# A new order of the split work in the prefix, and feed-forward weights kept in PSUM until both parts are made

**Trace summary.** The page is one execution under the profiler, slowest core; times in us unless marked ns, Lnnn a source line. Parts: engine busy times, 40 slices in busy tenths (PEclk is TensorE's granted clock), DMA queues, the critical chain, the costliest instruction groups (busy, mean ns, idle before and its releaser), DMA issues.

```text
span 366.1 us, 5190 instructions; the slowest of 8 cores (364.5 to 366.1 us)
## 1 busy us (share of the span) xinstructions
PE 353.5 (97%) x1744; PEld 298.5 (82%) x1744; DVE 269.0 (73%) x450; ACT 187.2 (51%) x320; POOL 252.9 (69%) x206
## 2 busy tenths in 40 slices
PE   7898999999999999999999999999999999999995
PEld 5687888888778878888888888888898888888884
DVE  5888768877879993987566466536969997889812
ACT  4555646556567866867545564454655324231310
POOL 1456867788888874966643765564368999999950
PEclk9999999999999999989999999999999999999999
DMA  7994000001000440742053434499537899798503
GB/s 178 288 326 150 2 2 0 0 2 57 2 1 0 81 121 0 195 152 65 23 144 88 115 57 88 135 184 210 105 74 155 186 246 180 188 157 196 59 0 115
DMA packets 23641, 39.60 MB, mean 108 GB/s; under 512 B 3136, under 2 KB 5952, under 8 KB 23616
## 3 DMA queue, kind: packets, MB, share of 16 engines
q1 hardware_dynamic: 23616, 39.28, 45.2%
HBM read 38.22 MB, written 1.05 MB: 107 GB/s over the span
## 4 chain that ended last, share of the span: by engine, by line
PE 80%; DVE 7%; POOL 5%; issue 2%; DMA 2%; ACT 2%; SPq 1%; DVEq 0%; POOLq 0%
PE bank_st L194 13%; PE bank_st L196 13%; PE bank_st L195 13%; PE bank_tr L719 4%; PE bank_k L194 4%; PE bank_k L196 4%; PE bank_k L195 4%; PE bank_v L196 3%; PE bank_v L194 3%; PE bank_v L195 3%; PE bank_tr L194 3%; PE bank_tr L195 3%; PE bank_tr L196 3%; POOL arena L1519 2%; DMA arena<-in_x 2%
## 5 line engine op out<-in xcount | busy, mean ns | idle before, releaser
L1482 POOL TENSOR_TENSOR w_ring_r<-w_ring,w_ring_r 128x512 fp32r<-128x512 f32 (+1 forms) x67 | 91.1, 1373 | 39.4 <-ACT w_ring_r L1259 39.0
L1519 POOL TENSOR_TENSOR arena<-arena,k_decay 128x512 f32<-128x512 f32 (+3 forms) x52 | 54.4, 1072 | 11.3 <-PE bank_st L196 10.5
L1259 ACT CAST w_ring_r<-w_ring 128x512 fp32r<-128x512 f32 (+1 forms) x71 | 41.9, 607 | 39.1 <-DVE w_ring L1087 36.9
L1083 DVE SCALAR_TENSOR_TENSOR w_ring<-arena,w_ring 128x512 f32<-128x512 int32 x26 | 36.1, 1389 | 0.0
L1294 ACT CAST arena_r<-arena 128x1024 fp32r<-128x1024 f32 (+6 forms) x30 | 25.7, 869 | 17.8 <-POOL arena L1519 17.8
L194 PE MATMUL bank_st<-xt_own_r,w_ring_r 128*128 128x512 f32 (+1 forms) x96 | 34.5, 359 | 0.0
L195 PE MATMUL bank_st<-xt_own_r,w_ring_r 128*128 128x512 f32 (+1 forms) x96 | 34.2, 356 | 0.0
L196 PE MATMUL bank_st<-xt_own_r,w_ring_r 128*128 128x512 f32 (+1 forms) x96 | 34.1, 356 | 0.0
L1005 DVE TENSOR_TENSOR arena_r<-arena,arena_r 128x1024 fp32r<-128x1024 f32 (+6 forms) x30 | 32.8, 1118 | 0.8 <-ACT arena_r L1294 0.7
L1501 POOL TENSOR_TENSOR arena<-arena,rot 128x384 f32<-128x384 f32 (+1 forms) x16 | 22.6, 1415 | 13.2 <-DVE arena_r L1005 12.7
L1533 POOL TENSOR_TENSOR rot<-rot,arena 128x512 f32<-128x512 f32 x16 | 20.7, 1295 | 13.9 <-ACT rot L1311 13.9
(11 more groups left out here) (175 smaller groups left out, 1016.0 us busy)
## 6 DMA issues: line engine op xcount, KB each, us to landing
w_ring<-in_w_attn SPq DMA_DIRECT2D x32, 256.0 KB, 4.5
arena<-in_w_ffn SPq DMA_DIRECT2D x32, 256.0 KB, 5.5
w_ring<-in_w_scale SPq DMA_DIRECT2D x64, 128.0 KB, 5.5
arena<-in_x SPq DMA_DIRECT2D x5, 512.0 KB, 9.3
states<-in_lora SPq DMA_DIRECT2D x10, 256.0 KB, 4.5
w_ring<-in_w_attn SPq DMA_DIRECT2D x8, 192.0 KB, 6.4
x_own<-in_x SPq DMA_DIRECT2D x2, 512.0 KB, 10.0
arena<-in_c_q_decay SPq DMA_DIRECT2D x4, 256.0 KB, 5.1
```

Source lines behind the costliest of these rows:

```text
L1083: dve.scalar_tensor_tensor(w_full(p), stage[u % STAGES].bitcast(I32), CENTER, w_full(p), ALU.subtract, ALU.mult)\
L1259: act.copy(w_hi(p)[:, cols], w_full(p)[:, cols]).then_inc(w_hi_ready, 1)
L1482: pool.tensor_tensor(lo, full, hi.bitcast(F32), ALU.subtract).then_inc(w_lo_pool, 1)
L1519: ins = pool.tensor_tensor(dst[:, heads, :], v, dec, ALU.mult)
```

**Starting point.**

| what | before |
|---|---|
| median of 3 runs | 367.07 us |
| the profiled execution's own time | 367.93 us |
| its span (slowest core; 364.5 to 366.1) | 366.1 us |
| TensorE busy | 353.5 us (97%) |
| VectorE, ScalarE, GpSimd busy | 269.0, 187.2, 252.9 us |
| the chain of waits: TensorE, VectorE, GpSimd | 80%, 7%, 5% |

**Reference program.**

```
x = x + attn(layernorm(x)); x = x + ffn(layernorm(x))       # x: 2 x 2048 x 512, float32
attn: q, k, v = x@wq.T (16 heads), x@wk.T, x@wv.T (4 heads each), RoPE on q and k, heads of 128
      per block: o = (q@k.T * decay_mask)@v + (q*q_decay)@state
                 state = block_decay*state + (k*k_decay).T@v ;  then o@wo.T
ffn:  w_up, w_down = (int4 - 7.5) * scale (one scale for 64 inputs), 512 -> 2048 -> 512
      relu(x@w_up + b_up + x@A_up@B_up) ; h@w_down + b_down + h@A_down@B_down
```

**Change tried.** In the prefix, decayed values are made in three units a chunk (group 2; group 3; groups 0 and 1) in place of two, chunks 2 and 3 are loaded and normalized one by one, and most queues get another order; chunk 4 is transposed behind the values of chunk 3. In the feed-forward stage GpSimd scales all 32 pieces (6 before), the sum with the low-rank product stays in PSUM for pieces 6 and on, ScalarE copies the high part from there, and VectorE subtracts to get the low part from there; the next low-rank product into that bank waits for it. The residual's bias is added earlier. The core of the diff:

```diff
-X_GROUPS = 1 + CHUNKS // 2
-LN_GROUPS = ((0,), (1,)) + tuple((n, n + 1) for n in range(2, CHUNKS, 2)) + ...
-LN_ON_POOL = (3, 4, 5)
+X_GROUPS = 2 + CHUNKS // 2
+LN_GROUPS = ((0,), (1,), (2,), (3,)) + tuple((n, n + 1) for n in range(4, CHUNKS, 2)) + ...
+LN_ON_POOL = (3, 4, 5, 6)
+PREFIX_UNITS = ((2,), (3,), (0, 1))
-    LOW_ON_DVE = (0, 1, 4, 5, 7)
+    LOW_ON_DVE = (0, 1, 3, 6, 7, *range(FFN_FIRST + FFN_AHEAD, len(PIECES)))
 # SyncE: the loads
-            chunks = slice(0, 4) if i == 0 else slice(4, CHUNKS)
+            chunks = slice(0, 2) if i == 0 else slice(2, CHUNKS)
-            if p == KT + 1:
-                load_tok_tables(0)
+        load_tok_tables(0)
 # TensorE, the low-rank product
-            else:
-                pe.wait_ge(wf_ready, i - 1)
+            elif i - 2 < FFN_AHEAD:
+                pe.wait_ge(wf_ready, i - 1)
+            else:
+                pe.wait_ge(w_lo_dve, low_count(FFN_FIRST + i - 2, True))
 # TensorE, the prefix
-        transpose_x(3)
         values(2)
+        transpose_x(3)
         state_sums(1)
         for n in range(3, CHUNKS):
             keys(n)
+            if n == 3:
+                values(n)
             if n + 1 < CHUNKS:
                 transpose_x(n + 1)
-            values(n)
+            if n > 3:
+                values(n)
 # VectorE, the feed-forward weights
-            if i >= POOL_TILES:
-                ...
-                dve.scalar_tensor_tensor(w_full(p), stage[u % STAGES].bitcast(I32), CENTER, w_full(p), ALU.subtract, ALU.mult)
-            dve.tensor_tensor(w_full(p), bank_lora[i % 2][:, :], w_full(p), ALU.add).then_inc(wf_ready, 1)
+            product = bank_lora[i % 2][:, :]
+            dve.tensor_tensor(w_full(p) if i < FFN_AHEAD else product, product, w_full(p), ALU.add).then_inc(wf_ready, 1)
+        def low_in_psum(i):
+            p = FFN_FIRST + i
+            high_part_made(dve, p)
+            dve.tensor_tensor(w_lo(p), bank_lora[i % 2][:, :], w_hi(p).bitcast(F32), ALU.subtract).then_inc(w_lo_dve, 1)
 # VectorE, the prefix (a part)
-        for n in range(3, PRE_CHUNKS + 1):
-            rotate_keys(n)
-            for u in range(2):
-                low_decayed(n - 1, u)
+        for n in range(4, PRE_CHUNKS + 1):
+            if n == PRE_CHUNKS:
+                rotate_keys(n)
+            low_decayed(n - 1, 0)
+            low_decayed(n - 1, 1)
+            if n < PRE_CHUNKS:
+                rotate_keys(n)
+            low_decayed(n - 1, 2)
             low_of_transposed(("x", n + 1))
             if n == PRE_CHUNKS:
                 low_of_transposed(("k", n))
-            low_keys(n)
...
+            low_keys(n)
 # ScalarE
-            if 7 <= n < 11:
-                high_weight(2 * KT + n - 7)
+            if 4 <= n < 8:
+                high_weight(2 * KT + n - 4)
+            if i + FFN_AHEAD + SCALE_AHEAD < len(FFN_PIECES):
+                center_stage(i + FFN_AHEAD + SCALE_AHEAD)
 # GpSimd
-        for n in range(2, CHUNKS):
-            if 2 < n <= PRE_CHUNKS:
-                pool.wait_ge(vd_lo_ready, 2 * (n - 1) + 1)
+        for n in range(3, CHUNKS):
             add_keys(n)
...
-            if i + FFN_AHEAD - 1 < len(FFN_PIECES):
-                low_weight(FFN_FIRST + i + FFN_AHEAD - 1)
+            if i == 0:
+                low_weight(FFN_FIRST + FFN_AHEAD - 1)
+            if i + FFN_AHEAD + SCALE_AHEAD < len(FFN_PIECES):
+                scale_weight(i + FFN_AHEAD + SCALE_AHEAD)
```

More of the change, by code:

```diff
@@ L50 @@
 LN_CHUNKS = CHUNKS + OWN_CHUNKS
-X_GROUPS = 1 + CHUNKS // 2
-LN_GROUPS = ((0,), (1,)) + tuple((n, n + 1) for n in range(2, CHUNKS, 2)) + tuple((n,) for n in range(CHUNKS, LN_CHUNKS))
-LN_ON_POOL = (3, 4, 5)
+X_GROUPS = 2 + CHUNKS // 2
+LN_GROUPS = ((0,), (1,), (2,), (3,)) + tuple((n, n + 1) for n in range(4, CHUNKS, 2)) + tuple((n,) for n in range(CHUNKS, LN_CHUNKS))
+LN_ON_POOL = (3, 4, 5, 6)
 LN_STEPS = [(kind, i) for i in range(len(LN_GROUPS)) for kind in ("statistics", "scale")
@@ L122 @@
 LORA_FIRST = 2 * W
-POOL_TILES = 6
 FIRST_UPS = 4
@@ L127 @@
 FFN_AHEAD = 6
+SCALE_AHEAD = 2
 LORA_LHS = {"up": 0, "down": D}
@@ L349, in program @@
     lora_hi_ready, lora_lo_ready = sem("lora_hi_ready"), sem("lora_lo_ready")
-    stage_read_pool, stage_read = sem("stage_read_pool"), sem("stage_read")
+    stage_read_pool = sem("stage_read_pool")
     lora_ready, wf_ready = sem("lora_ready"), sem("wf_ready")
@@ L383, in stage_used @@
     def stage_used(eng, u):
-        if u < POOL_TILES:
-            eng.wait_ge(stage_read_pool, u + 1)
-        else:
-            eng.wait_ge(stage_read, u - POOL_TILES + 1)
+        eng.wait_ge(stage_read_pool, u + 1)
     def lora_cols(col, count):
@@ L459, in program, with units, unit_of, units_until @@
         for w, j in ((w_ring_r, 0), (w_ring_r, 1), (w_ring, 1)))
-    def live_vd(n, u):
-        return DH * next(h for h in range(2 * GROUP) if h % GROUP >= first_live[n][HALVES[u][h // GROUP]])
+    def units(n):
+        return PREFIX_UNITS if n < PRE_CHUNKS else HALVES
+    def unit_of(n, g):
+        return next(i for i, unit in enumerate(units(n)) if g in unit)
+    def units_until(n, i=-1):
+        return sum(len(units(m)) for m in range(n)) + range(len(units(n)))[i] + 1
+    def unit_vd(n, i):
+        unit = units(n)[i]
+        live = [(g % 2 * GROUP + first_live[n][g]) * DH for g in unit if first_live[n][g] < GROUP]
+        return vd[0 if unit[0] in HALVES[0] else 1], slice(live[0], (unit[-1] % 2 + 1) * W)
     def q_slot(hh):
@@ L563, in _ @@
         load_x(4)
+        load_x(5)
         for i in range(ln_group_of(PRE_CHUNKS), X_GROUPS):
@@ L568, in _ @@
         sp.dma_start(b_up, dram["b_up"]).then_inc(ffn_tables_loaded, 16)
-        for i in range(5, ln_group_of(PRE_CHUNKS)):
+        for i in range(6, ln_group_of(PRE_CHUNKS)):
             load_x(i)
@@ L602, in _ @@
         for i in range(FFN_AHEAD, len(FFN_PIECES)):
+            if i == FFN_AHEAD + 2:
+                sp.wait_ge(ob_ready, TASKS)
+                sp.dma_start(b_down, dram["b_down"][0:1, :].partition_broadcast(P)).then_inc(b_down_loaded, 16)
             load_piece(FFN_FIRST + i)
@@ L659, in values, with state_sums @@
             project_by_token(bank_v, n, KT).then_inc(vproj_ready, 1)
-        def state_sums(n, halves=(0, 1)):
+        def state_sums(n, groups=HALF_ORDER):
             pe.wait_ge(k_lo_ready, n + 1)
             k_hi, k_lo, _ = k_tok[n % 2]
-            for u in halves:
-                pe.wait_ge(vd_lo_ready, 2 * n + u + 1)
+            for i, unit in enumerate(units(n)):
+                if unit[0] not in groups:
+                    continue
+                pe.wait_ge(vd_lo_ready, units_until(n, i))
                 if n >= PRE_CHUNKS:
-                    pe.wait_ge(sum_decayed, (n - PRE_CHUNKS) * HKV + 2 * u + 2)
-                for g in HALVES[u]:
+                    pe.wait_ge(sum_decayed, (n - PRE_CHUNKS) * HKV + HALF_ORDER.index(unit[-1]) + 1)
+                for g in unit:
                     if first_live[n][g] == GROUP:
@@ L673, in state_sums @@
                     cols, c0 = slice(g * DH, (g + 1) * DH), first_live[n][g] * DH
-                    v = tuple(t[:, g % 2 * W + c0:(g % 2 + 1) * W] for t in vd[u][:2])
+                    v = tuple(t[:, g % 2 * W + c0:(g % 2 + 1) * W] for t in vd[0 if g in HALVES[0] else 1][:2])
                     mm = split_product(pe, bank_st[g][:, c0:W], (k_hi[:, cols], k_lo[:, cols]), v,
@@ L843, in _ @@
         transpose_x(2)
-        state_sums(0, (0,))
+        state_sums(0, HALVES[0])
         keys(2)
-        state_sums(0, (1,))
+        state_sums(0, HALVES[1])
+        values(2)
         transpose_x(3)
-        values(2)
         state_sums(1)
@@ L851, in _ @@
             keys(n)
+            if n == 3:
+                values(n)
             if n + 1 < CHUNKS:
                 transpose_x(n + 1)
-            values(n)
+            if n > 3:
+                values(n)
             if n >= PRE_CHUNKS:
-                state_sums(n - 1, (0,))
+                state_sums(n - 1, HALVES[0])
                 transpose_k(n)
-                state_sums(n - 1, (1,))
+                state_sums(n - 1, HALVES[1])
             else:
@@ L968, in rotate_keys @@
         def rotate_keys(n):
-            if n in (0, 4):
-                dve.wait_ge(tok_tables_loaded[n // 4], 32)
+            if n in (0, 2):
+                dve.wait_ge(tok_tables_loaded[n // 2], 32)
             dve.wait_ge(kproj_ready, n + 1)
             if n >= 2:
-                dve.wait_ge(sum_ready, 2 * (n - 1))
+                dve.wait_ge(sum_ready, units_until(n - 2))
             c0 = live_col(n)
@@ L1000, in low_keys, with low_decayed @@
             dve.tensor_tensor(lo, full, hi.bitcast(F32), ALU.subtract).then_inc(k_lo_ready, 1)
-        def low_decayed(n, u):
-            dve.wait_ge(vd_hi_ready, 2 * n + u + 1)
-            hi, lo, full = (t[:, live_vd(n, u):2 * W] for t in vd[u])
+        def low_decayed(n, i):
+            dve.wait_ge(vd_hi_ready, units_until(n, i))
```

(159 more changed lines are left out.)

6 lines of the change are left out of this document (removed).

**After the run.** Change in run time: +2.4%.

The changed kernel took 376.47 us (median of 4 runs, 374.48 to 377.34) beside 367.10 us before: 1.0244 times as long, with an interval of 1.0201 to 1.0287. It is slower by about 9.4 us. The profiled execution took 374.48 us, and its cores' spans were 368.1 to 372.5 us. A ratio is worked out over all the runs compared, so it can differ by up to 0.3 percentage points from that of the two medians.

A forecast was written before the change was run, and what follows sets the result against it. The prediction took TensorE to bound the kernel almost everywhere, busy for 353.5 of 366.1 us. From 367.1 us it took 1.3 us for the prefix and 0.3 us for the feed-forward half: 365.5 us, range 362.3 to 368.6.

The forecast's parts named there:

- The feed-forward half: Feed-forward stage: TensorE is busy for all of 300 to 340 us, so the weights' change wins only 0.3 us.
- gets a little lighter: Feed-forward steps: GpSimd, full at 20.00 of 20 us, gets one scaling of about 1.31 us in place of 1.52.
- should be covered: Feed-forward PSUM banks: addition, copy and subtraction take some 2 us, against two steps of more than 2.5 us each.
- a quarter of 5.6 us of waits: Prefix: of 5.6 us of TensorE waits that the new order can reach, a quarter, 1.3 us, is won.
- The rival: Prefix: third split unit costs VectorE about 0.26 us a chunk, two thirds reaching TensorE: 369.2 us; slower side's chance 0.25.

**Why the prediction was wrong.**

The forecast was 365.5 us with a range up to 368.6, faster with a chance of 0.62; measured were 376.47 us, slower by 9.4 us. Two steps failed. The forecast had no term at all for the largest single cause: the residual's bias was moved ahead of the feed-forward steps. With that alone put back as before, the changed kernel took 371.47 us, so 5.0 of the 9.4 us are its; with that alone put into the kernel before, 366.8 us became 371.3 us. And it counted the new prefix as a gain of 1.3 us, where that alone made the kernel before 4.0 to 4.9 us slower.

- **The feed-forward half "has little to win", so 0.3 us for it.** The first part was right: in the steady steps TensorE had 94 matmuls to 20 us, against 91 before, whatever GpSimd did. But the step from "little to win" to "little can happen" failed. It looked at the steady state and not at the transition into it, where each piece has a date. The bias shares its buffer with the attention's values, so its transfer can start only when TensorE has made its last attention product. It was issued at 258.75 us and landed 6.5 us later. GpSimd, which works through its instructions in the written order, waited 5.15 us for it, ahead of the low part that TensorE needed next. TensorE stopped for 1.1 to 3.2 us, by core. On cores 0 and 4 its clock then fell to 1.2 GHz, which took 1.7 us more on each.
- **GpSimd "gets a little lighter".** It did: 14.79 busy us of 20 late in the steps, where it had been 20.00. But what counted were about 4 us ahead of the steps. With GpSimd's low parts moved ahead of the bias, so that the wait was gone and only the three additions (3.98 us together) stood ahead of the scalings of the pieces 6 and 7, the time was still 375.86 us beside 368.07; with the wait and one addition left, 375.59 us beside 367.18. Two dates hang on the same queue, and missing either stops TensorE.
- **A bank held until both parts are made "should be covered".** It isn't quite. Some 2 us of work against two steps of more than 2.5 us each is right for the steady state. At the start of the steps, the sum of the first such piece and its low part stand in VectorE's order behind the hidden values' high parts of the first two steps (1.39 and 1.13 us). TensorE waited 1.15 us for it, and with the PSUM part alone the kernel took 368.55 us beside 366.8 us.
- **The prefix gives back a quarter of 5.6 us of waits, 1.3 us.** This failed in sign. The new prefix alone, in the kernel before, took 371.7 us beside 366.8 us. The wait for a low weight part on VectorE (1.5 us) did go, with 0.2 to 0.9 us left for such parts on GpSimd, by core, but the waits for decayed values grew from 1.8 us in 4 stops to 3.1 us in 7. About 2.2 us are lost on cores whose clock stays up. The rest comes from a term that the sum left out: TensorE is now idle for about 1.5 of the 6 us from 36 to 42, and behind that the clock of three cores of the changed kernel fell to 1.2 GHz, about 1.7 us on each. No run took the new prefix out of the changed kernel, so its share there is known only from what it costs alone.
- **The rival: 0.26 us a chunk for the third unit, two thirds of it passed on, 369.2 us.** The direction was right and the price too small. The 1.12 us in it was a mean over subtractions of all sizes; those of 128x1024 took 1.369 us. Over the prefix the most frequent low parts of decayed values went from 20 x 1.369 us to 25 x 1.121 + 8 x 1.498 us, 12 us more, or 1.0 us a chunk:

```profile
L1005 DVE TENSOR_TENSOR arena_r<-arena,arena_r 128x1024 fp32r<-128x1024 f32 x20 | 27.2, 1369 | 0.8 <-ACT arena_r L1294 0.7
```

```profile
L1024 DVE TENSOR_TENSOR arena_r<-arena,arena_r 128x512 fp32r<-128x512 f32 x25 | 27.3, 1121 | 3.9 <-ACT arena_r L1330 3.5
L1024 DVE TENSOR_TENSOR arena_r<-arena,arena_r 128x1024 fp32r<-128x1024 f32 x8 | 12.0, 1498 | 0.0
```

The first fence is of the kernel before (core 0), the second of the changed one (core 1), each from 0 to 160 us on its slowest core. A half-size subtraction cost far more than half here. But this isn't shown to be what delays TensorE. With the keys rotated first again, the kernel before with the new prefix took 372.08 us (ratio 1.0101); with groups 2 and 3 merged into one subtraction again, and new waits for ScalarE, 371.22 us (ratio 1.0101). Both left the loss in place. Which lines of the new prefix cost its 2.2 us stays open.

Each alone in the kernel before, the three parts cost 1.12% (bias), 1.08% (prefix) and 0.61% (PSUM), 2.8% in all, and together they cost 2.44%. Each of these numbers is known to 0.3 to 0.7 points only, so it isn't shown that they cost less together than alone. The profiled execution of the changed kernel has one reason why they could: the clock fell in the prefix on cores 1, 3 and 7, and behind 259 us on cores 0 and 4, so no core paid for both.

**What to carry to other kernels.**

Moving work "earlier" on an in-order engine moves its waits too: before it is moved, look up when its last input lands and which instruction behind it has a date. Price a change to a saturated steady state at the transition into it, where the slack is one instruction deep and not one step. On eight cores count a stop of 2 us of TensorE as up to 4, since the slowest core can be one whose clock fell: on core 0 of the changed kernel a stop of 2.4 us cost 4.1 us with the fall behind it.

**What the runs showed of the hardware.**

A stop costs more than its length, and unevenly. TensorE of core 1 of the changed kernel was idle for 1.7 of the 6 us from 36 to 42 us in total, then ran at a granted clock of 0.50 from 42 to 44 us; core 0, idle for 1.6 of the same 6 us, kept 1.00. From 280 to 300 us of the run with the additions behind the low parts, the mean clock was 0.83 on cores 2 and 5 and 0.91 on core 0, all behind the same stop of 3.4 us. The Trainium skill, "TensorE: Matmul & The Clock Gate", Part 1, describes two states, 1.2 and 2.4 GHz, set by how busy the engine has been. The trace agrees in both levels, 0.50 and 1.00, and these falls came during or behind idle time.

A lower clock came without any stop too: in the profiled execution of the kernel before it was 0.81 to 0.83 from 150 to 160 us, on all eight cores, with TensorE busy throughout. The profiled executions of the other kernels had 1.00 there.

VectorE's subtraction of 128x512 from SBUF took 0.68 us in one place and about 1.6 us in another, next to GpSimd's work. Timelines of VectorE and of GpSimd in the changed kernel, core 0:

```profile
69.94 3.23 DVE L1024 TENSOR_TENSOR arena_r<-arena,arena_r 128x512 fp32r<-128x512 f32 x2
74.35 0.68 DVE L1024 TENSOR_TENSOR arena_r<-arena,arena_r 128x512 fp32r<-128x512 f32 x1
```

```profile
67.56 3.35 POOL L1571 TENSOR_TENSOR arena<-arena,k_decay 128x512 f32<-128x512 f32 x3
70.88 1.74 POOL L1533 TENSOR_TENSOR w_ring_r<-w_ring,w_ring_r 128x512 fp32r<-128x512 f32 x1
74.51 1.66 POOL L1552 TENSOR_TENSOR arena<-arena,rot 128x512 f32<-128x512 f32 x1 [1.89 <-DVE rot L1010]
```

GpSimd was busy from 67.56 to 72.62 us, which covers all but the last half microsecond of the slow pair; the quick one started at 74.35 us, when GpSimd was idle and 0.16 us ahead of its next instruction. The other way round, GpSimd's splits of hidden values took 1.31 us in the changed feed-forward stretch, where VectorE reads PSUM, and 1.57 us before, where it scaled from SBUF. The Trainium skill, "GPSIMD Engine Reference", section 1 (Specifications), has GpSimd share its SBUF interfaces with VectorE, with contention for VectorE instructions that have two SBUF inputs. The trace agrees: the slow subtractions read two tiles of SBUF beside a busy GpSimd.
